# A decoder's narrow attentions: who normalises the items, and who writes the block-wise keys

## The diff under test

GpSimd normalises the items at the start of a step (ahead of the first subtraction) instead of VectorE. ScalarE writes the keys once, densely (`k`); four DMAs per pair on SyncE's queue copy rows j, j+4, ... into block j of `k_wide`, which GpSimd has zeroed once per buffer set. The columns of the query and key weights are dealt out in another order on the host, so that head j of a group has every fourth row. The order of a few operations on TensorE and VectorE is swapped, and the load of `head_rows` goes.

```diff
-EARLY = 16 * 4
+EARLY = 16 * 3
...
+    def zero_keys(self, eng, parity):
+
+        eng.memset(self.buf.k_wide[:, parity, :, :, :], 0.0).then_inc(self.s.zeroed[parity], 1)
...
+    def normalise(self, pool, p):
+        n = self.base + p
+        if p == 0:
+            wait_all(pool, self.guards.get("tiles", ()))
+        wait_for(pool, self.s.xnT_psum, n - 1)
+        self.core.normalise(pool, self.phase * PAIRS + p, self.buf.xn[:, p % 2, :, :]).then_inc(self.s.xn_ready, 1)
+
+    def spread_keys(self, sync, p):
+
+        n = self.base + p
+        wait_for(sync, self.s.qk_ready, n + 1)
+        sync.wait_ge(self.s.zeroed[p % 2], self.buffer_set)
+
+        wait_for(sync, self.s.score_psum, (n - 1) * 4)
+        for j in range(QUADS):
+            rows = slice(j, 128, QUADS)
+            sync.dma_start(self.buf.k_wide[rows, p % 2, :, j, 0:self.KP],
+                           self.buf.k[rows, p % 2, :, 0:self.KP]).then_inc(self.s.k_spread[p % 2], 16)
...
         if chunks[0] == 0:
             wait_for(pe, self.s.qk_ready, self.base + p + 1)
+            wait_for(pe, self.s.k_spread[p % 2], ((self.base + p) // 2 + 1) * 16 * QUADS)
...
-        for j in range(QUADS):
-            last = act.activation(self.buf.k_wide[:, p % 2, :, j, 0:self.KP], keys, ACT.Identity,
-                                  bias=self.k_bias[:, j:j + 1], scale=self.core.head_rows[:, j:j + 1])
-        last.then_inc(self.s.qk_ready, 1)
+        act.activation(self.buf.k[:, p % 2, :, 0:self.KP], keys, ACT.Identity, bias=self.cols[:, 1:2]).then_inc(
+            self.s.qk_ready, 1)
...
+        if r == 1 and front:
+            front.spread_keys(sync, front_pair)
...
             if middle:
                 middle.add_bias(pool, middle_pair)
+            if upcoming:
+                upcoming.normalise(pool, upcoming_pair)
             if middle:
                 middle.subtract_max(pool, middle_pair, 0)
...
+            if front:
+                front.project_v(pe, front_pair)
+                yield True
             if back:
                 back.weigh_values(pe, back_pair, 2)
-                yield True
-            if front:
-                front.project_v(pe, front_pair)
                 yield True
...
-            if upcoming:
-                upcoming.normalise(dve, upcoming_pair)
-                yield True
...
+            if middle and not lean:
+                middle.find_max(dve, middle_pair, 3)
+                yield True
             if back:
                 back.divide_by_sums(dve, back_pair, 1)
-                yield True
-            if middle and not lean:
-                middle.find_max(dve, middle_pair, 3)
                 yield True
...
             self0.set_ones(pool)
+            self0.zero_keys(pool, 0)
+            self0.zero_keys(pool, 1)
```

More of the change, by code:

```diff
@@ L82, in __init__ @@
         self.ident_bf = self.sbuf("ident_bf", [128, 128], BF16)
-        self.head_rows = self.sbuf("head_rows", [128, QUADS])
         slots = PHASES * PAIRS
@@ L133, in find_rstd, with normalise, load_constants @@
                            ALU.pow).then_inc(self.rstd_ready, 1)
-    def normalise(self, dve, slot, xn):
-        dve.wait_ge(self.rstd_ready, slot + 1)
+    def normalise(self, eng, slot, xn):
+        eng.wait_ge(self.rstd_ready, slot + 1)
         for u in range(2):
-            last = dve.tensor_scalar(xn[:, u, :], self.x[:, 2 * (slot % PAIRS) + u, :], self.moments[:, slot, u, 0:1],
+            last = eng.tensor_scalar(xn[:, u, :], self.x[:, 2 * (slot % PAIRS) + u, :], self.moments[:, slot, u, 0:1],
                                      self.rstd[:, slot, u:u + 1], ALU.subtract, ALU.mult)
         return last
-    def load_constants(self, sync, identity, head_rows):
+    def load_constants(self, sync, identity):
         sync.dma_start(self.ident[:, :], identity).then_inc(self.early_loaded, 16)
-        sync.dma_start(self.head_rows[:, :], head_rows).then_inc(self.early_loaded, 16)
     def load_pair(self, sync, x, pair):
@@ L177, in __init__ @@
         self.ones_ready = core.sem("narrow_ones_ready")
+        self.zeroed = [core.sem(f"narrow_zeroed{n}") for n in range(2)]
+        self.k_spread = [core.sem(f"narrow_k_spread{n}") for n in range(2)]
 class NarrowBuffers:
@@ L185, in sb @@
             return core.sbuf(f"{name}_{what}", shape, dt, span)
-        self.k_wide = sb("k_wide", [128, 2, 2, QUADS, TOK], span=(4 * phase, last - 1))
+        self.k_wide = sb("k_wide", [128, 2, 2, QUADS, TOK], span=(first, last - 1))
         self.q = sb("q", [128, 2, 2 * TOK], span=(4 * phase, last - 1))
+        self.k = sb("k", [128, 2, 2, TOK], span=(4 * phase, last - 1))
         self.v = sb("v", [TOK, 3, 2, HEADS // 2, 2, 32], span=(first, last))
@@ L195, in __init__ @@
         self.row_max = sb("row_max", [TOK, 4, 8])
-        self.scores = sb("scores", [TOK, 4, 8, TOK])
+        self.scores = sb("scores", [TOK, 4, 8, TOK], span=(4 * phase, last))
         self.probsT = sb("probsT", [TOK, 2, 8 * TOK])
@@ L236, in __init__ @@
         self.w, self.cols, self.b_out = sb("w", [C, 4, C]), sb("cols", [C, 3]), sb("b_out", [TOK, C])
-        self.k_bias = sb("k_bias", [C, QUADS])
         setup = (min(4 * phase - 4, 9), max(0, 4 * phase))
@@ L298, in set_ones @@
         eng.memset(odd[:, :, :, :, 16 + PVW:32], 0.0).then_inc(self.s.ones_ready, 1)
+    def zero_keys(self, eng, parity):
+        eng.memset(self.buf.k_wide[:, parity, :, :, :], 0.0).then_inc(self.s.zeroed[parity], 1)
     def scale_weights(self, dve):
         dve.wait_ge(self.weights_loaded, EARLY if self.base == 0 else 16 * self.loads)
-        dve.tensor_tensor(self.k_bias[:, :], self.core.head_rows[:, :], self.cols[:, 1:2].to_broadcast([C, QUADS]), ALU.mult)
         last = dve.tensor_copy(self.bv_wide[:, :], self.cols[:, 2:3].to_broadcast([C, TOK]))
@@ L498, in copy_qk @@
         wait_for(act, self.s.score_psum, (n - 1) * 4)
+        wait_for(act, self.s.k_spread[p % 2], n // 2 * 16 * QUADS)
         act.activation(self.buf.q[:, p % 2, :], self.bank_front[:, 0:256], ACT.Identity, bias=self.cols[:, 0:1])
         keys = self.bank_front[:, 256:256 + 2 * self.KP].rearrange("p (u k) -> p u k", u=2)
-        for j in range(QUADS):
-            last = act.activation(self.buf.k_wide[:, p % 2, :, j, 0:self.KP], keys, ACT.Identity,
-                                  bias=self.k_bias[:, j:j + 1], scale=self.core.head_rows[:, j:j + 1])
-        last.then_inc(self.s.qk_ready, 1)
+        act.activation(self.buf.k[:, p % 2, :, 0:self.KP], keys, ACT.Identity, bias=self.cols[:, 1:2]).then_inc(
+            self.s.qk_ready, 1)
     def copy_v(self, act, p):
@@ L528, in copy_headsT @@
         act.copy(self.buf.heads_outT[:, :, :].rearrange("p u t -> p (u t)"), self.bank_front[:, 0:256]).then_inc(self.s.headsT_ready, 1)
[L532 to L537, removed]
     def add_bias_to_scores(self, dve, p, chunk):
@@ L2153, in _ @@
                     core.load_pair(sync, d["x"], 0)
-                    core.load_constants(sync, d["identity"], d["head_rows"])
+                    core.load_constants(sync, d["identity"])
                     self0.load_weights(sync)
@@ L2195, in _ @@
                         self1.set_ones(pool)
+                        self1.zero_keys(pool, 0)
+                        self1.zero_keys(pool, 1)
                     if (step, r) == (11, 0):
@@ L2285, in layout_constants @@
         onehot[bucket_of(n - (TOK - 1)), (n - (TOK - 1)) % (2 * TOK)] = 1.0
-    head_rows = (np.arange(C)[:, None] // HD % QUADS == np.arange(QUADS)[None, :]).astype(np.float32)
-    return {"identity": identity, "head_rows": head_rows, "causal": causal, "onehot": onehot}
+    return {"identity": identity, "causal": causal, "onehot": onehot}
 def lay_out(i):
@@ L2293, in stack, with deal @@
         return np.stack(matrices, axis=1)
+    rows = np.arange(C)
+    source = rows // 32 * 32 + rows % QUADS * HD + rows % 32 // QUADS
+    def deal(w, cols):
+        w[:, 0:2], cols[:, 0:2] = w[:, 0:2, source], cols[source, 0:2]
     a = {name: np.asarray(value) for name, value in i.items()}
@@ L2334, in lay_out @@
     arrays.update(layout_constants())
+    for name in ("self0", "self1", "cross1"):
+        arrays[name + "_w"], arrays[name + "_cols"] = np.array(arrays[name + "_w"]), np.array(arrays[name + "_cols"])
+        deal(arrays[name + "_w"], arrays[name + "_cols"])
     return {name: np.ascontiguousarray(value) for name, value in arrays.items()}
```

## What the kernel has to compute

```python
x = x + _L1_attn_ref(_layernorm(x, axis=-1), ...)
...
q, k, v = (jnp.transpose(qkv, (2, 0, 3, 1, 4))[i] for i in range(3))
scores = jnp.einsum('bhqd,bhkd->bhqk', q, k) * scale
scores = scores + compute_bias(N, N, rel_bias_table)
attn = jax.nn.softmax(scores, axis=-1)
out = jnp.einsum('bhqk,bhkd->bhqd', attn, v)
```

## Where the time went without the edit

| stretch (us) | what runs | PE busy | DVE busy | ACT busy | POOL busy |
|---|---|---|---|---|---|
| 8 to 10, then 10 to 12 | `self0`, first pair | 1.48, 0 | 0, 0 | 0.48, 1.81 | 0.39, 0 |
| 290.0 to 304.4 | `self1`, first softmax | 8.88 | 12.61 | 9.38 | 8.93 |
| 304.4 to 317.0 | `self1`, full pair | 11.57 | 12.26 | 11.35 | 9.09 |
| 355.0 to 367.0 | `cross1`, full pair | 11.79 | 9.90 | 10.52 | 7.30 |

### Profiler output for the unedited kernel

One profiled execution on the slowest core, in us unless ns is written; L12 is line 12 of the kernel. 1 busy time (PEld: TensorE's weight loads), 2 busy tenths in 40 slices (PEclk: granted clock), 3 DMA queues, 4 the chain that ended last, 5 costly groups with the idle time before them and its releaser, 6 DMA issues.

```text
span 439.0 us, 8834 instructions; the slowest of 8 cores (435.1 to 439.0 us)
## 1 busy us (share of the span) xinstructions
PE 379.3 (86%) x3329; PEld 305.2 (70%) x3329; DVE 314.5 (72%) x744; ACT 228.4 (52%) x379; POOL 198.1 (45%) x242
## 2 busy tenths in 40 slices
PE   2869877989999998979999997967988999997784
PEld 1445565669798986869999997834655777664464
DVE  2589936767886887783667774598999889652885
ACT  3359752553544655362222233256888988774431
POOL 3176793332312545330144423275676656641442
PEclk9999987998999999998999999996999999966998
DMA  6600000000170000030048730000000000000001
GB/s 96 210 0 2 2 0 1 1 8 1 51 247 1 0 2 2 1 64 1 1 93 96 88 98 0 1 1 1 9 7 10 9 2 1 1 2 0 1 12 39
DMA packets 13206, 12.83 MB, mean 29 GB/s; under 512 B 4219, under 2 KB 11563, under 8 KB 12780
## 3 DMA queue, kind: packets, MB, share of 16 engines
q1 hardware_dynamic: 13164, 12.26, 13.3%
HBM read 9.64 MB, written 2.62 MB: 28 GB/s over the span
## 4 chain that ended last, share of the span: by engine, by line
PE 60%; DVE 17%; issue 9%; ACT 7%; POOL 4%; DMA 2%; SPq 1%; POOLq 0%; DVEq 0%; ACTq 0%
PE banks L425 7%; PE banks L1361 6%; PE banks L414 4%; PE banks L441 4%; PE banks L1346 3%; PE banks L1347 3%; PE banks L1348 3%; PE banks L1039 3%; PE banks L1075 3%; PE banks L1050 3%; PE banks L1017 2%; PE banks L1064 2%; DVE narrow_b_row_max L560 2%; DVE narrow_b_scores L554 2%; PE banks L1770 2%
## 5 line engine op out<-in xcount | busy, mean ns | idle before, releaser
L348 POOL TENSOR_TENSOR narrow_b_scores<-narrow_b_scores,narrow_b_row_max 128x1024 f32<-128x1024 f32 (+1 forms) x32 | 49.7, 1562 | 22.7 <-DVE narrow_b_row_max L560 22.7
L1406 ACT ACTIVATE moe_gate<-banks 128x512 f32<-128x512 f32 x32 | 19.1, 597 | 62.0 <-PE banks L1348 62.0
L965 POOL TENSOR_TENSOR cross_probs<-cross_exps,cross_inv_sums 128x616 f32<-128x616 f32 x16 | 19.5, 1219 | 62.9 <-DVE cross_inv_sums L1232 62.9
L425 PE MATMUL banks<-ident,narrow_b_scores 128*128 128x128 f32 (+1 forms) x256 | 37.3, 292 | 5.1 <-ACT narrow_b_scores L478 4.2
L1472 DVE TENSOR_TENSOR moe_hidden<-moe_gate,banks 128x512 f32<-128x512 f32 x32 | 22.0, 686 | 25.8 <-ACT moe_gate L1406 25.7
L425 PEld LDWEIGHTS banks<-ident,narrow_b_scores 128*128 128x128 f32 (+1 forms) x256 | 30.0, 152 | 14.7 <-ACT narrow_b_scores L478 8.2
L348 POOL TENSOR_TENSOR narrow_a_scores<-narrow_a_scores,narrow_a_row_max 128x1024 f32<-128x1024 f32 x16 | 30.7, 1930 | 20.6 <-DVE narrow_a_row_max L560 20.6
L484 ACT COPY narrow_b_probsT<-banks 128x1024 f32<-128x1024 f32 (+1 forms) x32 | 32.4, 1013 | 12.9 <-PE banks L425 12.6
L1361 PE MATMUL banks<-moe_wd,moe_hidden 128*128 128x128 f32 x256 | 34.3, 277 | 0.8 <-DVE moe_hidden L1472 0.5
L1361 PEld LDWEIGHTS banks<-moe_wd,moe_hidden 128*128 128x128 f32 x256 | 31.2, 191 | 1.6 <-issue 0.8
L478 ACT ACTIVATE narrow_b_scores<-narrow_b_scores 128x1024 f32<-128x1024 f32 (+1 forms) x32 | 28.7, 898 | 5.1 <-POOL narrow_b_scores L348 5.0
(11 more groups left out here) (278 smaller groups left out, 1135.7 us busy)
## 6 DMA issues: line engine op xcount, KB each, us to landing
bias_lines<-self_line SPq DMA_DIRECT2D x1, 2048.0 KB, 24.1
moe_gate_raw<-in_moe_gate SPq DMA_DIRECT2D x1, 1024.0 KB, 6.2
moe_up_raw<-in_moe_up SPq DMA_DIRECT2D x1, 1024.0 KB, 10.3
moe_wd<-in_moe_down SPq DMA_DIRECT2D x1, 1024.0 KB, 11.9
self_bias<-bias_lines SPq DMA_DIRECT2D x1, 1024.0 KB, 6.0
x_all<-in_x SPq DMA_DIRECT2D x4, 128.0 KB, 5.7
self_w<-in_self_w SPq DMA_DIRECT2D x2, 256.0 KB, 3.1
cross_w_raw<-in_cross_wq SPq DMA_DIRECT2D x1, 512.0 KB, 8.2
```

Source lines behind the costliest of these rows:

```text
L348: pool.tensor_tensor(scores, scores, self.buf.row_max[:, chunk, :].unsqueeze(2).to_broadcast([TOK, 8, self.KL]), ALU.subtract).then_inc(se ...
L425: last = pe.transpose(self.banks_probsT[0:self.KL, h * TOK:(h + 1) * TOK], self.buf.scores[:, chunk, h, 0:self.KL], self.core.ident[:, :])
L965: pool.tensor_tensor(self.probs[:, r % 2, :, :], self.exps[:, r % 2, :, :], self.inv_sums[:, r % 2, :].unsqueeze(2).to_broadcast([TOK, 8, ...
L1406: act.activation(self.gate[:, e % 2, :, :], self.bank_gate[e % 2].rearrange("p (f t) -> p f t", f=self.F_TILES), ACT.Silu).then_inc(self.g ...
```

## Expected

With VectorE relieved, TensorE was to bound the full `self1` steps at about 11.9 us. From 443.5 us, plus 6.0 at the start, minus 6.4 of gains, came 443.1 us, 8 times in 10 between 439.8 and 446.6 us.

## On the chip

Slower: a run takes 0.74% more time than it did.

The changed kernel takes 445.99 us (median), the kernel before 443.03 us on the same chip; the ratio is 1.0074, 95% interval 1.0044 to 1.0103. That is 3 us, or 0.7%, slower. (Medians are over all runs; the ratios leave out one disturbed run of a series at the most.) In the profiled execution the slowest core spans 444.2 us, and the work moved as meant: VectorE is busy 304.8 us instead of 314.5, ScalarE 212.6 instead of 228.4, GpSimd 220.7 instead of 198.1.

The account below looks back on a forecast made before the run.

Parts of the forecast that it names:

- a loss of 6.0 us at the start: First pair of `self0`: keys land at 20.5 to 21 us, scores start 6.0 us later, and the shift reaches the end.
- the 2.9 us of the full steps: Full steps without VectorE's normalising, bound by TensorE in `self1`: gain 2.2 us for three there, 0.7 us for one in `self0`.
- the 2.8 us of `self1`'s first softmax: First softmax of `self1`: without normalising on VectorE, TensorE does not idle ahead of the scores and stays fast, gaining 2.8 us.
- later key DMAs fit: Steps after the start: four DMA issues and 2.0 us to land fit between keys and scores of the same step.
- the same place of `self0`: First softmax of `self0`: gain of only 0.4 us, as GpSimd's added 0.9 us delays the first subtraction.
- `cross1`: `cross1` steps: bound by TensorE with unchanged work; ScalarE's three saved activations gain 0.3 us.
- The strongest way to the other side: Whole kernel: 446.5 us if first keys land at 22 us or later and `self1`'s first softmax gets no faster clock.

## Looking back

### Why the prediction was wrong

The forecast was 443.1 us, a loss of 6.0 us at the start and gains of 6.4 us that cancel it. The measured 445.99 us lies within the range, but the kernel is clearly slower, which had a chance of 0.33. The loss came; the step that failed is the gains, above all the 2.9 us of the full steps and the 2.8 us of `self1`'s first softmax.

**The main cause of the outcome** is the late start of the first pair's scores. Four DMAs now carry the first block-wise keys, in the queue behind the first layer's weight loads; they land 4.9 us after their issue, against 1.8 us for all later pairs, and TensorE is idle for 6.68 us. The step to the second pair's statistics is 6.07 us longer (median of eight cores, 18.52 against 12.45 us). With only this pair's keys written by ScalarE again, and everything else as changed, the kernel took 440.96 us instead of 445.99: ratio 0.9941 to the kernel before, where the full change has 1.0074. The Trainium skill, "DMA: Bandwidth & Descriptors", section "Queues, rings and completion order", says that each DMA engine consumes descriptors in ring order; the trace agrees, with 4.9 us to land behind the loads and 1.8 us without them.

**Right: the late start and its size, the size in part by luck.** 6.0 us were forecast and 6.07 us measured, and the shift was not absorbed: ScalarE's keys for that one pair gave back 5.08 us of that step and 5.0 us of the whole. But the forecast took 7.7 us from issue to landing, which from 13.65 us would give 21.35 us and not its 20.5 to 21. On the slowest core SyncE came to the four DMAs at 13.01 us and issued the last at 15.0; it landed after 6.1 us, and the scores began at 21.30 us. Some 0.99 us of the step was not the DMAs': it stayed when ScalarE wrote these keys, and was gone when ScalarE wrote all keys and GpSimd zeroed no key buffers. Right too: later key DMAs fit, as TensorE waited for none of them.

**Wrong: the gains in the full steps.** The forecast said that without VectorE's normalising TensorE becomes the bound of a `self1` step at about 11.9 us, worth 2.2 us in three steps, and 0.7 us in `self0`. The three steps took 38.42 us before and 38.52 us after; the `self0` step grew by 0.32 us. The work did not leave the path, it changed engines on it: normalising a pair takes GpSimd 1.58 us, not the 0.9 us that the forecast assumed, and it stands between the statistics and the first subtraction, in a loop that each step must go round: statistics (VectorE), variance, root, bias, normalising and two subtractions (GpSimd), exponentials (ScalarE), transposes (TensorE), output and the next statistics. So TensorE did not become the bound. With the second item of each pair left out of GpSimd's normalising the full steps of `self1` fell by 0.72 to 0.78 us for 0.79 us taken away. With the normalising moved and the keys left as they were the kernel took 442.07 us, ratio 0.9997 (0.9978 to 1.0016): the move without the DMAs is worth nothing measurable. The order of a few operations was swapped in all these kernels, and its share is not known. The forecast had charged GpSimd's longer order to `self0`'s first softmax alone. The Trainium skill, "GPSIMD Engine Reference", section "Engine selection", calls one-input operations on GpSimd roughly line-rate; at this size the measurement differs, 0.79 us for one 128x128 `tensor_scalar` against 0.33 us on VectorE, and it decides.

**Wrong: the first softmax of `self1`.** Forecast 2.8 us, because TensorE would not idle ahead of the scores and would stay fast. Measured 0.64 us (17.89 to 17.25 us): TensorE's idle time ahead of the scores fell from 2.11 to 0.82 us, but the one ahead of the transposes before them grew from 2.41 to 3.27 us, through GpSimd's later first subtraction, and the scores ran at 2.09 us as before. With GpSimd normalising half the items the scores ran in 1.63 to 1.68 us on five of the cores and the stretch took 15.40 us (median), so most of the forecast's gain was to be had, behind GpSimd. In the same place of `self0` 0.4 us were forecast and 0.22 us came.

**Wrong in sign, small: `cross1`.** Forecast 0.3 us of gain; its three steps grew from 32.51 to 33.19 us. Their chain of waits had run almost wholly through TensorE; now it passes through GpSimd's normalising (1.58 us) and first subtraction (1.20 us).

**Left out: the mixture's end.** While the mixture, layer 0's feed-forward block, runs with `self1`'s first pair, TensorE waited 2.88 us for ScalarE's four key activations and now waits 1.42 us for the one. On cores with a granted clock of 1.00 that stretch fell from 23.8 to 22.4 us, and to 22.4 us with the keys changed alone, while it took 23.85 us with the normalising changed alone. So the keys gave 1.4 us, the change's largest gain; the rest of the fall of the median, from 24.60 to 22.36 us, is a clock of 0.93 on four cores of the kernel before. ScalarE's saving had been priced in `cross1` only. In the step before it the normalising gave 0.46 us (19.96 to 19.50 us), also not forecast.

The strongest way to the other side, 446.5 us, named late first keys and a clock that does not come back in `self1`'s first softmax. The second half happened; the first keys came by 21.3 us, so the first half did not, and what filled the gap was GpSimd's loop. The steps named here add up to about 4.4 us of loss where the times differ by 3.0; the difference is not assigned, as other stretches differ by more than that between the cores of one run.

### What to carry to other kernels

A DMA put in place of an engine's copies must be priced where it is first used: a transfer of 1.8 us cost 5 us because the queue held the weight loads, and leaving that one use on the engine made the whole change faster than the kernel before (0.9941). Whether another place in the queue would have done the same was not tried. When work moves off the engine that bounds a step, look for the loop that closes from step to step and count the new engine's time in it, at a measured duration of that very operation. And look for the same copies in stages where other work shares the engine: there the saving was the largest.

### What the runs showed of the hardware

GpSimd's `tensor_scalar` of 128x128 took 0.79 us, longer than its addition of two 128x256 tensors (0.73 us); the cost goes by more than the number of elements.

VectorE's operations still stall behind GpSimd after the change, only other ones: a copy of 128x1024 that took 0.68 us in the kernel before took 2.42 us, ending about 0.5 us after a subtraction on GpSimd that ran when it began, and a product of 16x128 took 1.42 us instead of 0.27. The Trainium skill, "SBUF — State Buffer", section "Who interferes with whom", says that a VectorE copy or `tensor_scalar` in a two-port mode, or an operation with two SBUF inputs against a GpSimd read, waits for GpSimd's whole instruction where that was issued first; the trace agrees, with 2.42 against 0.68 us.

The granted TensorE clock differs between cores in the same stretch of one execution. In the kernel after, the step from 70 to 97 us, where layer 0's attention over the context starts, took 24.25 us on a core at 1.00, which is 2.4 GHz, and 28.03 us on one at 0.88, which ran part of it at 1.2 GHz. With GpSimd normalising half the items, the last `cross1` step took 15.60 us at full clock and up to 17.49 us on five cores whose clock fell. The slowest core counts, so this is a part of the kernel's time that no step's median shows.
